# First half's projection, norm and first feed-forward chunks inside the last passes of the first attention; the retention gain as a scale of copies

**Profiler page.** One profiled execution on the slowest core, in us unless ns is written; L12 is line 12 of the kernel. 1 busy time (PEld: TensorE's weight loads), 2 busy tenths in 40 slices (PEclk: granted clock), 3 DMA queues, 4 the chain that ended last, 5 costly groups with the idle time before them and its releaser, 6 DMA issues.

```text
span 635.4 us, 12848 instructions
## 1 busy us (share of the span) xinstructions
PE 563.4 (89%) x5102; PEld 492.1 (77%) x5102; DVE 450.0 (71%) x1183; ACT 270.7 (43%) x563; POOL 143.6 (23%) x151
## 2 busy tenths in 40 slices
PE   5799999789998877899897899997899958899997
PEld 4578988668875655788686788887789958689987
DVE  3877687878574866546984678767786944998873
ACT  3345566424335744465221644452234211635351
POOL 0232322300010310000002667852000000445320
PEclk9969999769999977779999999999799977899999
DMA  8930000000020002100008100000010000232101
GB/s 291 411 126 2 2 2 2 3 1 1 2 67 1 1 2 55 31 1 3 2 0 349 49 2 0 2 2 2 0 68 2 2 3 0 68 123 77 67 1 34
DMA packets 8395, 29.43 MB, mean 46 GB/s; under 512 B 1808, under 2 KB 3472, under 8 KB 6032
## 3 DMA queue, kind: packets, MB, share of 16 engines
q1 hardware_dynamic: 8336, 28.61, 12.5%
HBM read 28.08 MB, written 0.52 MB: 45 GB/s over the span
## 4 chain that ended last, share of the span: by engine, by line
PE 69%; DVE 20%; ACT 5%; issue 4%; POOL 1%; DMA 0%; SPq 0%; DVEq 0%; ACTq 0%
PE psum L541 19%; PE psum L522 14%; PE psum L642 6%; PE psum L613 6%; PE psum L598 5%; DVE RC L1433 5%; PE psum L568 4%; PE psum L553 4%; PE psum L532 3%; PE psum L585 3%; DVE PR L1531 1%; PE psum L513 1%; ACT RC L1018 1%; DVE PR L1799 1%; PE psum L698 1%
## 5 line engine op out<-in xcount | busy, mean ns | idle before, releaser
L1018 ACT ACTIVATE RC<-BIG,nbias 128x2048 bf16<-128x2048 uint16 x31 | 62.0, 2001 | 41.6 <-DVE nbias L1381 37.9
L1433 DVE TENSOR_SCALAR RC<-BIG,cand 128x2048 bf16<-128x2048 uint16 x93 | 67.4, 780 | 0.0
L1939 POOL TENSOR_TENSOR KQV<-FV,hmask 128x256 f32<-128x256 f32 (+1 forms) x32 | 28.7, 919 | 141.6 <-DVE FV L1597 141.6
L553 PEld LDWEIGHTS psum<-onesb,RC 128*128 128x128 bf16 x1488 | 43.4, 97 | 20.1 <-issue 11.8
L553 PE MATMUL psum<-onesb,RC 128*128 128x1 bf16 x1488 | 45.6, 164 | 11.9 <-DVE RC L1433 10.2
L613 PE MATMUL psum<-KQV 128*128 128x256 f32 x192 | 52.8, 402 | 1.8 <-issue 1.8
L1052 ACT ACTIVATE PR<-PR,nmx 128x256 f32<-128x256 f32 x64 | 32.0, 500 | 41.6 <-DVE nmx L1536 41.5
L1912 DVE TENSOR_TENSOR BIG_r<-RC,BIG_r 128x512 fp32r<-128x512 f32 x32 | 45.0, 1456 | 5.9 <-ACT BIG_r L1267 5.9
L1950 POOL TENSOR_SCALAR BIG<-ident,rinv 128x128 f32<-128x128 f32 x64 | 37.8, 602 | 33.5 <-DVE rinv L1513 32.6
L1989 POOL TENSOR_TENSOR CTX_r<-RA,CTX_r 128x2048 fp32r<-128x2048 f32 x3 | 14.2, 4721 | 113.1 <-DVE CTX_r L1334 113.1
L613 PEld LDWEIGHTS psum<-KQV 128*128 128x128 f32 x192 | 34.2, 196 | 6.8 <-issue 3.8
(11 more groups left out here) (264 smaller groups left out, 1351.7 us busy)
## 6 DMA issues: line engine op xcount, KB each, us to landing
RA<-in_fw SPq DMA_DIRECT2D x8, 1024.0 KB, 4.8
RC<-in_ffn_w SPq DMA_DIRECT2D x2, 1024.0 KB, 11.6
RA<-in_lin_w SPq DMA_DIRECT2D x2, 1024.0 KB, 17.9
CTX<-in_ctx SPq DMA_DIRECT2D x1, 1792.0 KB, 16.2
rows<-in_rows SPq DMA_DIRECT2D x1, 1738.0 KB, 7.2
RB<-in_mask SPq DMA_DIRECT2D x2, 512.0 KB, 5.6
RC<-in_eq_w SPq DMA_DIRECT2D x1, 1024.0 KB, 4.9
RC<-in_ek_w SPq DMA_DIRECT2D x1, 1024.0 KB, 7.0
```

The costliest lines, as they stand in the source:

```text
L553: ins = pe.matmul(ps[:, q:q + 1], smask[:, q, i * P:(i + 1) * P], onesb[:], start=(i == 0), stop=(i == 15))
L1018: act.activation(smask[:, 0, :], KEY[:, 0, :], ACT.Sign, bias=nbias[:], accum_out=signs[:])\
L1433: dve.tensor_scalar(smask[:, q, :], key(q, phase), cand[:, q:q + 1], None, ALU.is_lt)\
```

**Starting point.**

- median of 3 runs: 636.58 us (636.48 to 643.29)
- the profiled execution's own time: 637.22 us
- its span: 635.4 us
- TensorE busy: 563.4 us (89% of the span)
- VectorE busy: 450.0 us (71%)
- ScalarE busy: 270.7 us (43%)
- GpSimd busy: 143.6 us (23%)
- mean granted clock of TensorE: 0.934
- chain of waits: TensorE / VectorE / ScalarE: 69% / 20% / 5%

**Computes.**

```python
def _L0_xattn_ref(tgt, memory, ...):
    ...                                  # diagonal self-attention, then a norm: x
    a = softmax(einsum('bhnd,bhmd->bhnm', qh, kh) / sqrt(d))       # 8 heads, 512 keys
    ca = einsum('bhnm,bhmd->bhnd', a, vh).transpose(0, 2, 1, 3).reshape(Bx, N, Cx)
    ca = ca @ mha_out_w.T + mha_out_b
    x = _ln(x + ca, ln2_g, ln2_b)
    ff = relu(x @ lin1_w.T + lin1_b) @ lin2_w.T + lin2_b           # 256 -> 1024 -> 256
    return _ln(x + ff, ln3_g, ln3_b)

def _L0_attn_ref(x, Wq, Wk, Wv, Wg, Wo, gn_weight):
    ...                                  # rotary q and k, chunks of 64, decays: o (B, N, 4, 128)
    o = o * rsqrt(mean(o * o) + EPS) * gn_weight                   # gn_weight: 128 long
    o = o.reshape(B, N, 512) * silu(x @ Wg)
    return o @ Wo

def _L0_ffn_ref(x, W1, b1, W2, b2, ...):
    s = sort(abs(w).ravel()); thr_bot = s[k - 1]; thr_top = s[n - k]   # for W1, W2, b1, b2
    w1s = w + 0.8 * w * tier             # tier: -1 above thr_top, 1 below thr_bot
    ...
```

**Change tried.** The projection of the first half (`amo`, 0) moves to the end of pass 5 of the first attention, its sum and statistics on VectorE into pass 6, its norm to the end of pass 6, its transpose into pass 7, and the first two of its four feed-forward chunks (`af1`) into pass 8, ahead of the value product. What is left of the stage is put in another order, with half steps of the bisection between, and the second half's projection comes behind the first half's fourth chunk. In the retention one half step moves behind the first `bq` product. In the third block ScalarE copies the second half's transposed tokens ahead of the first half's GELUs. The retention norm's weight leaves GpSimd, which multiplied the gates by it, and becomes a per-partition scale of ScalarE's copies of the transposed outputs. `job_order` follows TensorE's new order, and `gn` moves from the row constants to the column constants; both are left out here. Hunks in the order of the file: TensorE, ScalarE, VectorE, GpSimd.

```diff
@@ -569,6 +576,33 @@
                                     start=(k == 0), stop=(k == 1))
             ins.then_inc(filled((p + "V", i)), 1)
 
+        def ffn_in(name, w1, h):
+            fm(name, w1, 2 * name[-1], FT, half[h])
+
+        def ffn_out(one, two, e, h, n_f, hid, w2, between=()):
+            for f in range(n_f):
+                written(pe, (one, e, h, f))
+            ps = claim(pe, (two, e, h)).rearrange("p (c n) -> p c n", c=2)
+            for j in range(2):
+                at = (2 * h + j) * P
+                for k in range(2 * n_f):
+                    ins = pe.matmul(ps[:, j, :], hid[:, k, at:at + P], w2[:, k, :],
+                                    start=(k == 0), stop=(k == 2 * n_f - 1))
+                    if j == 1 and k == 2 * n_f - 1:
+                        ins.then_inc(filled((two, e, h)), 1)
+                    if (j, k) in between:
+                        search()
+
+        def attended(h):
+            loaded("mo_w")
+            written(pe, ("aO", 4 * h + 3))
+            tm(("amo", h), FT, h, a_mo, 2)
+
+        def a_turned(h):
+            pe.wait_ge(S("a_z2"), h + 1)
+            to_fm("aT2", h, Z)
+            written(pe, ("aT2", h))
+
         def attention(p, wk, wv, n_s, steps):
             w = D // (4 * n_s) * 2
             per = 2 if n_s == 2 else 4
@@ -619,6 +653,12 @@
                         search()
                 if i + 1 < NB:
                     keys_values(p, wk, wv, i + 1)
+                if p == "a" and i == 7:
+                    a_turned(0)
+                if p == "a" and i == NB:
+                    loaded("lin1_w", "lin2_w")
+                    for f in range(2):
+                        ffn_in(("af1", 0, 0, f), a_l1, 0)
                 if steps and i < NB and long_batch(i):
                     search()
                 if i > 0:
@@ -628,23 +668,8 @@
                     pv(i - 1)
                 if steps and i < NB and long_batch(i):
                     search()
...
+                if p == "a" and i == 5:
+                    attended(0)
 
 
         loaded("ident", "v_w")
@@ -672,24 +697,17 @@
         loaded("ctx")
         attention("a", a_wk, a_wcv, 2, 1)
         search()
-        search()
-        loaded("mo_w")
-        for h in range(NH):
-            written(pe, ("aO", 4 * h + 3))
-            tm(("amo", h), FT, h, a_mo, 2)
-        search()
-        loaded("lin1_w", "lin2_w")
-        for h in range(NH):
-            pe.wait_ge(S("a_z2"), h + 1)
-            to_fm("aT2", h, Z)
-            written(pe, ("aT2", h))
-            for f in range(4):
-                ffn_in(("af1", 0, h, f), a_l1, h)
-                if (h, f) == (0, 0):
-                    search()
+        ffn_in(("af1", 0, 0, 2), a_l1, 0)
+        search()
+        ffn_in(("af1", 0, 0, 3), a_l1, 0)
+        attended(1)
         search()
         ffn_out("af1", "af2", 0, 0, 4, a_hid, a_l2, [(0, 7)])
-        ffn_out("af1", "af2", 0, 1, 4, a_hid, a_l2, [(1, 7)])
+        a_turned(1)
+        for f in range(4):
+            ffn_in(("af1", 0, 1, f), a_l1, 1)
+        search()
+        ffn_out("af1", "af2", 0, 1, 4, a_hid, a_l2, [(0, 7)])
 
         def retention_input(n, t):
             w = b_wv if n == "bv" else b_wg
@@ -748,6 +766,8 @@
         b_turned(0)
         for n in b_w:
             fm((n, 0), b_w[n], 0, FT, half[0])
+            if n == "bq":
+                search()
         loaded("rv_w", "rg_w")
         for t in range(2):
             retention_input("bv", t)
@@ -1038,6 +1058,8 @@
                     r = n % 4
                     if p == "a" and s == 0:
                         search()
+                    if p == "a" and (b, s) == (6, 1):
+                        norm(0)
                     act.wait_ge(S(p + "_max"), n + 1)
                     if b >= 2:
                         act.wait_ge(S(p + "_rinv"), n_s * (b - 1))
@@ -1056,6 +1078,7 @@
                 if b + 1 < NB:
                     keys_values(p, kb, n_s, b + 1)
                 elif p == "a":
+                    copy_fm(("aT2", 0), FT[:, :, half[0]])
                     search()
 
         TABLE = "natural_log_exp_and_others"
@@ -1075,24 +1098,23 @@
         copy_fm(("aT1", 1), FT[:, :, half[1]])
         search()
         attention("a", 2, "k_b")
-        search()
-        search()
-
-        def relu(h):
-            for f in range(4):
+
+        def relu(h, chunks):
+            for f in chunks:
                 copy_fm(("af1", 0, h, f), a_hid[:, 2 * f:2 * f + 2, half[h]], bias2("lin1_b", 2 * f), func=ACT.Relu)
 
-        norm(0)
-        copy_fm(("aT2", 0), FT[:, :, half[0]])
+        search()
+        relu(0, range(3))
+        search()
+        relu(0, range(3, 4))
         norm(1)
-        relu(0)
         copy_fm(("aT2", 1), FT[:, :, half[1]])
-        relu(1)
-        search()
+        relu(1, range(4))
         search()
         norm(0)
         norm(0)
         copy_fm(("bT", 0), FT[:, :, half[0]])
+        search()
         norm(1)
         norm(1)
 
@@ -1117,7 +1139,8 @@
 
         def turned_b(t):
             ps = finished(act, ("bOT", t)).rearrange("p (c n) -> p c n", c=4)
-            act.activation(b_ot[:, :, t * P:(t + 1) * P], ps, ACT.Copy).then_inc(taken(("bOT", t)), 1)
+            act.activation(b_ot[:, :, t * P:(t + 1) * P], ps, ACT.Copy, scale=col("gn", 0))\
+               .then_inc(taken(("bOT", t)), 1)
 
         values(0)
         gate(0)
@@ -1162,9 +1185,9 @@
         def gelu(e, h, f):
             copy_fm(("c1", e, h, f), c_hid[e][:, 2 * f:2 * f + 2, half[h]], BIASES[e](f), func=ACT.Gelu_apprx_tanh)
 
+        copy_fm(("cT", 1), FT[:, :, half[1]])
         gelu(0, 0, 0)
         gelu(0, 0, 1)
-        copy_fm(("cT", 1), FT[:, :, half[1]])
         search()
         gelu(0, 0, 2)
         gelu(0, 0, 3)
@@ -1535,6 +1558,8 @@
                             written(dve, ("dS", i, s))
                             dve.tensor_scalar(nmx[:, i % 2, 2 * s:2 * s + 2], rmx[:, i % 2, 2 * s:2 * s + 2], -1.0,
                                               None, ALU.mult).then_inc(S("d_max"), 1)
+                    if p == "a" and (i, s) == (6, 0):
+                        add_attention()
                     if i < NB and s > 0:
                         invert(i, s - 1)
                     if i > 0:
@@ -1562,6 +1587,15 @@
                     search()
                 if p == "d" and i in (1, 2):
                     high_part(i - 1)
+                if p == "a" and i == 6:
+                    normalise(0, Y, Z, norms[0], "a_z2", "ln2_g", "ln2_b")
+
+        def add_attention():
+            ps = finished(dve, ("amo", 0)).rearrange("p (c n) -> p c n", c=2)
+            y = Y[:, tiles[0], :]
+            dve.tensor_tensor(y, ps, y, ALU.add).then_inc(taken(("amo", 0)), 1)
+            written(dve, ("amo", 0))
+            statistics(0, Y)
 
         def high_part(i):
 
@@ -1608,8 +1642,6 @@
         attention("a", 2, 12, "cv_b")
         search()
         search()
-        add_norm(("amo",), 0, "a_z2", "ln2_g", "ln2_b")
-        search()
         add_norm(("amo",), 1, "a_z2", "ln2_g", "ln2_b")
         search()
         add_bias("lin2_b", "a_z2")
@@ -1662,7 +1695,6 @@
             o4 = b_o[:, t, :].rearrange("p (a n) -> p a n", a=4)
             dve.wait_ge(S("b_rms"), t + 1)
             link(dve.tensor_tensor(o4, o4, each(ms[:, t, :], 128), ALU.mult))
-            dve.wait_ge(S("b_gain"), t + 1)
             dve.tensor_tensor(b_o[:, t, :], b_o[:, t, :], b_g[:, t, :], ALU.mult).then_inc(S("b_gated"), 1)
 
         def add_retention(h):
@@ -1977,11 +2009,6 @@
                 d = dst[:, :, half[h]]
                 pool.tensor_tensor(d, d, turned[:, tiles[h], :], ALU.add)\
                     .then_inc(S("b_qk"), 1)
-        pool.wait_ge(S("ld_rows"), 16)
-        for t in range(NT):
-            written(pool, ("bg", t))
-            g4 = b_g[:, t, :].rearrange("p (a n) -> p a n", a=4)
-            pool.tensor_tensor(g4, g4, over(row("gn"), 4), ALU.mult).then_inc(S("b_gain"), 1)
         attention("d", 8, 4, 4)
         pool.wait_ge(S("f_x_low"), 2)
         for e in range(1, NE):
```

More of the change, by code:

```diff
@@ L64 @@
 CAUSAL_NEG = -1.0e30
-COLS = ["v_b", "q_b", "k_b", "cv_b", "lin1_b", "ffn_b1", "ffn_b2", "xq_b", "xk_b", "xv_b"]
+COLS = ["v_b", "q_b", "k_b", "cv_b", "lin1_b", "ffn_b1", "ffn_b2", "xq_b", "xk_b", "xv_b", "gn"]
 COL_N = {"v_b": 2, "q_b": 2, "k_b": 2, "cv_b": 2, "lin1_b": 8, "ffn_b1": 8, "ffn_b2": 2, "xq_b": 2,
-         "xk_b": 2, "xv_b": 2}
+         "xk_b": 2, "xv_b": 2, "gn": 1}
 COL_AT = {n: sum(COL_N[m] for m in COLS[:i]) for i, n in enumerate(COLS)}
 NCOL = sum(COL_N.values())
-ROWS = ["so_b", "ln1_g", "ln1_b", "mo_b", "ln2_g", "ln2_b", "lin2_b", "ln3_g", "ln3_b", "gn", "f_g",
+ROWS = ["so_b", "ln1_g", "ln1_b", "mo_b", "ln2_g", "ln2_b", "lin2_b", "ln3_g", "ln3_b", "f_g",
         "f_b", "ffn_b2", "xo_b", "br", "eb"]
-ROW_N = {n: D for n in ROWS} | {"gn": 128, "br": 8, "eb": 12}
+ROW_N = {n: D for n in ROWS} | {"br": 8, "eb": 12}
```

(43 more changed lines are left out.)

**Estimate beforehand.** It took TensorE to bound the first attention's passes that receive the first moved piece. The move's 3 to 4 us and the copy's 1.3 us, with nothing for GpSimd's scaling, made about 5 us saved: 631.5 us, range 626 to 637 us.

**Outcome.** The edit saved 2.6% of the run time.

The changed kernel took 619.11 us (median of 5 runs, 618.17 to 623.90) against 639.52 us for the kernel before in the same series (636.48 to 643.29); the ratio is 0.974 with a 95% interval of 0.970 to 0.978. A second series gave 623.21 us (618.13 to 623.76) against 634.65 us, ratio 0.981, interval 0.974 to 0.989. So the gain is 11 to 20 us, and at least 1% in both. The predicted 631.5 us and the range of 626 to 637 us were too slow.

The account below looks back on a forecast made before the run.

Parts of the forecast that it names:

- the move into the attention: First half's projection, transpose and two feed-forward chunks put into the first attention's last passes: 3 to 4 us saved, net.
- Stage behind the attention: From the attention to the retention's transpose: some 10 us sooner, less 2 us for new waits on VectorE.
- a wait that, once filled, keeps the clock high: Final attention pass, 2.79 us wait before the value product: filling it avoids the low clock's cost of about 4.5 us behind.
- What the attention pays back: Attention's last passes: 1.8 us for the projection, 2 us for the norm on VectorE, 1 us for two chunks.
- The scaling on GpSimd: Retention gain on GpSimd: its removal was called off the path, with no saving in the sum.
- The copy ahead of the GELUs: Earlier copy of cT takes the 1.57 us of four GELU pieces out of the chain: about 1.3 us saved.
- The other side: Attention: an earlier wait lowers the clock anyway, moved work costs double, chunks stay slow; near 638 us, no separate chance.

**Why the prediction was wrong.**

The prediction forecast a gain of about 5 us (631.5 us): 3 to 4 us by the move into the attention, 1.3 us by ScalarE's earlier copy, nothing by the scaling that leaves GpSimd. The measured gain is 20.4 us in the first series and 11.4 us in the second (ratios 0.974 and 0.981). The main cause is the one that it named, the projection, transpose and chunks of the first half moved into the attention: in the traces the first transpose for the retention starts 8.0 us sooner (175.73 to 167.74 us), and with the move alone the kernel took 629.80 us against 634.65 us. By medians of the second series that is 4.9 of the 11.4 us; the copy added 3.2 us and the scaling, which had been priced at nothing, 3.4 us. What the first series has beyond this is the spread of the same two kernels from run to run, for the changed one its clock (0.955 against 0.947 to 0.949).

- **Stage behind the attention, forecast 10 us shorter less 2 us of new waits.** Measured 10.7 us shorter (47.05 to 36.36 us), and this with the two waits for VectorE's key rebuild and the residual norm in it (0.93 and 1.14 us). The direction was right: 6.1 us of records left the stage, one half step of the bisection (1.2 us) moved behind it, and the records at its start ran at the high clock, 1.97 us for a chunk that had taken 3.78 us. The size was 2.7 us short. The prediction tied this to a wait that, once filled, keeps the clock high. That holds for the records right behind the wait; for the whole stage it is not shown, since with that wait open again (4.00 us) the stage had a clock of 0.92, and the changed kernel has 0.95 and 0.91 in two traces.
- **What the attention pays back, forecast 4.8 us.** Measured 2.8 us against the profiled kernel before: 1.3 us in pass 6, which began 0.1 us sooner, 1.4 us in pass 7 and 0.2 us in pass 8. That is 2.0 us less than forecast, and with the 2.7 us above it is what the forecast of the move missed at the retention's first transpose. (The split between the two is that of these traces. The clock alone can shift the attention's end as far: a trace of the kernel before with only the copy exchanged ends it at 131.09 instead of 128.68 us, and the stage behind it then takes 45.5 us.) The prediction added TensorE's 1.8 us for the projection to VectorE's 2 us for the norm as if each lay on one chain by itself. They overlap: in pass 6 the projection fills TensorE's 0.24 us of idle time and the masks are ready when TensorE asks for them, so that a sum over them takes 1.34 instead of 1.79 us, and VectorE's sum and statistics run while TensorE works. And the chunks ahead of the value product were priced at 1 us but cost next to nothing: with them taken out the wait is 4.00 us and not 2.79, as the transposes ahead of it ran in 2.60 instead of 3.76 us. With the chunks put behind the value product the transpose for the retention started at 173.13 us instead of 167.7 or 168.4 us.
- **The scaling on GpSimd, forecast off the path.** This step failed outright. The four products take 5.84 us on GpSimd and are done before VectorE's gating needs them, and still they cost 4.1 us. Beside them VectorE's three masks take 5.16 us instead of 2.07 and the small comparison 1.15 instead of 0.19 us, and TensorE waits for the masks. With the scaling put back alone the kernel took 626.62 us, 3.4 us over the 623.21 us of the changed one in the same series. With products of the same shape that nothing waits for, the trace loses the same 4.1 us. The kernel before showed it openly: three masks in 5.16 us in its VectorE timeline, and 4.5 us of waits for masks on TensorE (its lines of GpSimd, then of VectorE, stand under this point). The prediction asked who waits for GpSimd, and not who works beside it. The Trainium skill's page "SBUF — State Buffer", section "Who interferes with whom", has it as a rule: VectorE and GpSimd share one pair of ports as an exclusive lock, and an instruction of VectorE in a 2-port mode, or one with two inputs in SBUF beside a GpSimd instruction that reads SBUF, contends for it. The trace agrees: the masks start 1.7 us apart beside the products (213.37, 215.09 and 216.77 us in the kernel with the scaling put back) and 0.67 us apart without them. What replaced the products costs 87 ns on each of four copies on ScalarE (597 to 684 ns); the Trainium skill's page "ScalarE: Activation LUTs", section "What ACT_TABLE_LOAD costs", gives about 93 ns for each per-partition pointer operand, which is close.

```profile
218.71 5.84 POOL L1984 TENSOR_TENSOR BIG<-BIG,rows 128x512 f32<-128x512 f32 x4
```

```profile
218.88 1.15 DVE L1431 TENSOR_TENSOR below<-bkey,cand 128x32 f32<-128x32 uint16 x1
219.94 5.16 DVE L1433 TENSOR_SCALAR RC<-BIG,cand 128x2048 bf16<-128x2048 uint16 x3
```

- **The copy ahead of the GELUs, forecast 1.3 us.** This term, for ScalarE's copy of the third block's second half put ahead of the first half's GELUs, was too small. TensorE's wait for the copy fell by 1.9 us (2.61 to 0.69 us). Its stretch got 1.9 us shorter where the copy was the only edit (25.83 to 23.97 us), 2.5 us in the changed kernel, and 3.55 us (22.28 us) in two traces with products on GpSimd, by where the low clock fell in it. By medians it was worth 3.2 us in the new order (629.80 to 626.62 us, from four overlapping runs each) and nothing in the old one (ratio 1.001, 0.997 to 1.004), though some 2 us there by an estimate at like clocks.
- **The other side, forecast as a clock that falls all the same in the attention.** It did not cost what was feared. The lower level did reach pass 8 (a clock of 0.88 and 0.75 in two traces), but there it fell mostly on the transposes (2.78 and 3.76 us), ahead of the moved chunks, which took 3.62 and 3.87 us. The granted clock of the stage behind the attention rose from 0.85 to 0.95 and 0.91.
- **The range.** Of the 13.7 us between the two profiled spans, 8.0 us stand at the first transpose for the retention, 1.8 us come in the retention up to the transposes of its outputs (the 4.1 us of the masks less a half step of 1.2 us moved there and slower records of two products), 0.8 us behind them, where TensorE is busy 0.5 us less, 2.5 us at the copy, 1.2 us are lost in the last steps of the bisection at a clock of 0.81 instead of 0.87, and 1.8 us come in the rest, where no instruction is changed. The last two are clock alone. The changed kernel moved by 5 us from run to run for that reason, and the range of 11 us around a gain that was sized too small left no room for it.

How much of the 11 to 20 us is the clock and how much is the work stays partly open. At a clock of 0.937 the kernel before took 634.5 to 635.1 us; at 0.947 to 0.949 the changed one took 622.7 to 623.9 us. In these series no run of the one has the clock of a run of the other. Where the clocks of two kernels do meet, less is left than the medians say: at 0.942 the kernel with the move alone took 629.4 to 630.2 us (three runs) and the kernel before 631.9 us (one run), about 2 us apart and not 4.9. Two parallel lines through time and clock of the 20 runs of the kernel before and the ten of the changed one lie 5.7 us apart (4.2 to 7.2): by this estimate some 6 us are work at a like clock, near the forecast, and the rest comes with the higher mean clock. Part of that may be the change's own doing, by the waits that it fills, and no run separates it. Nor does the near figure make the forecast right: its sum left out the scaling.

**What to carry to other kernels.**

Ask for each piece of GpSimd work which VectorE instructions run beside it, and not only who waits for its result: 5.84 us of it off every chain cost 4.1 us, and what replaced it takes 0.35 us of ScalarE's time. Work placed ahead of an instruction that waits for another engine can be free up to the length of that wait (3.6 us in 4.0 us here); placed behind the same instruction it costs in full, and here more, 5.2 us for 3.6 us, as part of it ran at the low clock. Two costs on different engines in one pass are not added until it is clear that the pass has them one behind the other.

**What the runs showed of the hardware that was not expected.**

- One program has several times. The changed kernel ran at 618.1 to 619.3 us and at 622.7 to 623.9 us, the kernel before from 631.9 to 643.3 us, and VectorE's and ScalarE's busy times agree within 0.3 us where TensorE's differ by 5.9 us (557.7 and 551.8 us). The difference is where TensorE's granted clock is at the lower of its levels (1.2 instead of 2.4 GHz), which moves from run to run.
- A lower clock can follow a shorter wait: the bisection's last steps took 25.9 us at 0.87 in the two traces with the long wait ahead of them, 26.95 to 27.09 us at 0.81 in four traces without it, and 24.62 us at 0.93 in two more without it. What decides between the two is not shown.
- VectorE instructions of eight elements are held as long as large ones beside GpSimd: 1.23 us beside a product for one that takes 0.16 us alone, 1.07 us more, where the comparison of 32 elements took 0.96 us more.
